# Ternary weights by a clip and two ScalarE passes, and a new order of instructions around attention

**Trace summary.** One profiled execution on the slowest core, in us unless ns is written; L12 is line 12 of the kernel. 1 busy time (PEld: TensorE's weight loads), 2 busy tenths in 40 slices (PEclk: granted clock), 3 DMA queues, 4 the chain that ended last, 5 costly groups with the idle time before them and its releaser, 6 DMA issues.

```text
span 501.9 us, 7324 instructions
## 1 busy us (share of the span) xinstructions
PE 474.2 (94%) x2424; PEld 237.7 (47%) x2424; DVE 403.8 (80%) x734; ACT 248.5 (49%) x384; POOL 191.4 (38%) x207
## 2 busy tenths in 40 slices
PE   4997999999799999999999969899999999999995
PEld 3775884433455555555555524344444444444442
DVE  1378777656867999999999986799999989988782
ACT  2664997654554555444424221446544555455440
POOL 0000000000424777777778754233454443333510
PEclk9999999999999999999999988999999999999999
DMA  8996000056533889899978433033443433334433
GB/s 250 338 394 255 0 1 1 0 190 229 167 127 126 203 218 236 219 220 215 244 144 145 107 79 75 4 65 67 89 95 78 103 81 77 86 86 88 91 76 110
DMA packets 100511, 67.53 MB, mean 135 GB/s; under 512 B 76288, under 2 KB 82944, under 8 KB 99968
## 3 DMA queue, kind: packets, MB, share of 16 engines
q1 hardware_dynamic: 99792, 66.87, 50.9%
q10 hardware_dynamic: 688, 0.26, 0.2%
HBM read 45.61 MB, written 4.19 MB: 99 GB/s over the span
## 4 chain that ended last, share of the span: by engine, by line
PE 75%; DVE 13%; POOL 4%; issue 3%; ACT 2%; DMA 2%; SPq 1%; DVEq 0%; POOLq 0%; ACTq 0%
PE B L919 22%; PE B L825 11%; PE B L850 10%; PE B L941 9%; PE B L801 5%; PE B L772 5%; POOL RA L391 2%; DVE RA L1101 2%; PE B L911 2%; PE B L839 2%; PE B L757 1%; PE B L701 1%; PE B L720 1%; PE B L713 1%; DVE RA L1091 1%
## 5 line engine op out<-in xcount | busy, mean ns | idle before, releaser
L919 PE MATMUL B<-GA,RA 128*128 128x512 bf16 x512 | 116.2, 380 | 0.5 <-DMA RA<-RA 0.5
L850 PE MATMUL B<-VA,RA 128*128 128x512 f16 x384 | 88.1, 387 | 4.5 <-DVE RA L1091 4.5
L825 PE MATMUL B<-GA,RA 128*128 128x512 f16 x384 | 86.1, 379 | 2.7 <-DVE RA L1085 1.7
L391 POOL TENSOR_SCALAR RA<-RA,gam 128x1024 bf16<-128x1024 f32 x24 | 69.3, 2886 | 27.5 <-DVE RA L1101 18.8
L919 PEld LDWEIGHTS B<-GA,RA 128*128 128x128 bf16 x512 | 47.4, 98 | 60.6 <-issue 7.3
L565 ACT ACTIVATE RA<-B 128x512 f16<-128x512 f32 x32 | 17.4, 594 | 96.6 <-PE B L839 96.6
L941 PE MATMUL B<-VA 128*128 128x512 bf16 x256 | 60.0, 379 | 2.2 <-DMA VA<-VA 2.2
L850 PEld LDWEIGHTS B<-VA,RA 128*128 128x128 f16 x384 | 38.2, 100 | 48.8 <-issue 8.5
L825 PEld LDWEIGHTS B<-GA,RA 128*128 128x128 f16 x384 | 37.3, 98 | 49.1 <-issue 3.4
L650 ACT ACTIVATE GA<-B,unscale 128x512 f32<-128x512 f32 x64 | 43.2, 686 | 31.4 <-PE B L919 30.8
L1255 DVE SCALAR_TENSOR_TENSOR VA<-B,unscale,GA 128x512 f32<-128x512 f32 x64 | 47.0, 747 | 14.1 <-PE B L919 10.7
(11 more groups left out here) (126 smaller groups left out, 679.6 us busy)
## 6 DMA issues: line engine op xcount, KB each, us to landing
RA<-L_ffn_gate_w SPq DMA_DIRECT2D x16, 512.0 KB, 4.2
RA<-L_ffn_out_w SPq DMA_DIRECT2D x16, 512.0 KB, 4.0
RA<-L_ffn_val_w SPq DMA_DIRECT2D x16, 512.0 KB, 4.1
VA<-L_xattn_Wq SPq DMA_DIRECT2D x4, 1024.0 KB, 11.8
XA<-L_xattn_Wo SPq DMA_DIRECT2D x4, 1024.0 KB, 13.7
XA<-x SPq DMA_DIRECT2D x4, 1024.0 KB, 9.0
out<-XA SPq DMA_DIRECT2D x16, 256.0 KB, 2.2
VA<-L_xattn_w_kc_q SPq DMA_DIRECT2D x4, 384.0 KB, 5.6
```

What stands on the lines that cost most here:

```text
L391: pool.tensor_scalar(below, unit_p[:, i, :], gam[:, 3, m:m + 1], None, ALU.is_lt).then_inc(u_below, 1)
L825: mm = pe.matmul(B01[:, half, :], xnT[:, s, xp, m, :], GA[:, gp, m, b, 512 * half:512 * half + 512], start=(n == 0), stop=(n == 3 * DM - 1))
L850: mm = pe.matmul(B45[s][:, :], probT[:, s, pp, j, :], VA[:, b, vp, j, :], start=(j == 0 and n == 0), stop=(j == NJ - 1 and n == 2))
L919: mm = pe.matmul(bank, xqT[:, s, m, :], w[:, c // 2, m, 512 * (c % 2):512 * (c % 2) + 512], start=(first and m == 0), stop=(not first and ...
```

**Old kernel.**

| | value |
|---|---|
| median of three runs | 503.76 us |
| the profiled execution | 503.75 us, span 501.9 us |
| PE (TensorE) busy | 474.2 us, 94% |
| DVE (VectorE) busy | 403.8 us, 80% |
| ACT (ScalarE) busy | 248.5 us, 49% |
| POOL (GpSimd) busy | 191.4 us, 38% |

**Task.**

```python
q_hk = (layernorm(x) @ Wq.T).reshape(b, s, H, K)            # H=16, K=128, 4x512 rows of 512
q_r = einsum(q_hk, w_kc_q, W_qr)                            # per head, 64 wide
k_r = einsum("bld,hdr->bhlr", kv_rope, W_kr)                # kv_rope: 64 context rows of 128 per batch
attn = softmax(einsum("bhsr,bhlr->bhsl", q_r, k_r))
out = einsum(attn, kv_rope, w_kc_kv).reshape(b, s, H*K) @ Wo.T
x = x + tanh(g_xattn) * out

def bit_linear(x, w, b):
    scale_x = 127 / clip(max|x| over a row, 1e-5)
    x_dq = clip(round(x * scale_x), -128, 127) / scale_x
    gamma_w = clip(mean|w|, 1e-5)
    w_dq = clip(round(w / gamma_w), -1, 1) * gamma_w       # -1, 0 or 1, times gamma_w
    return x_dq @ w_dq.T + b
h = layernorm(x)
x = x + tanh(g_ffn) * bit_linear(silu(bit_linear(h, gate)) * bit_linear(h, val), out)   # hidden 2048
```

**Patch.**

- A unit becomes ternary in three passes over 1024 elements: VectorE clips it to plus and minus gamma, ScalarE multiplies by 1/gamma and adds the rounding constant, ScalarE subtracts the constant and writes bf16. GpSimd's pass is gone. `means` computes 1/gamma in place of the two thresholds.
- The last four groups of the values matrix, not two, stand among the score halves, of tiles 0 and 1. The first loads of weight units wait for 8 groups in place of 16.
- The rows of t+1 are turned between the score halves of t. ScalarE copies them, and sums the units, ahead of the copies of the probabilities; VectorE takes the low part between the two maxima.
- At the end, VectorE normalises row tile 0 for the feed-forward layer in tile 14 and not ahead of the maxima of tile 15; ScalarE applies Silu to one column behind the last ternary unit, ahead of the two jobs left of attention.
- Loops of tile pairs are written out.

```diff
-            sp.wait_ge(v_done, H)
+            sp.wait_ge(v_done, NJ)
...
+                        if t > TB:
+                            sp.wait_ge(u_tern, 2 * (t - TB) + i - 1)
+                        load_unit(unit_p, MATS[t // TB - 1], i, t % 2, t % TB // 2, l_up)
+                        if t > TB:
+                            turn_terns(t - 1, i)
+                if t + 1 < NM * TB:
+                    load_sums(t + 1)
...
-            def below_half(n, m, i):
-
-                pool.wait_ge(l_up[i], 16 * (n // 2 + 1))
-                if n:
-                    pool.wait_ge(u_tern, n)
-                pool.tensor_scalar(below, unit_p[:, i, :], gam[:, 3, m:m + 1], None, ALU.is_lt).then_inc(u_below, 1)
...
                 act.wait_ge(l_us[i], 16 * (t + 1))
-                act.activation(unit_s[:, i, :], unit_s[:, i, :], ACT.Abs, accum_out=wsum[:, m, bass.ds(k, 1)])\
-                   .then_inc(u_sum, 1)
+                act.activation(unit_s[:, i, :], unit_s[:, i, :], ACT.Abs, accum_out=wsum[:, m, k:k + 1]).then_inc(u_sum, 1)
+
+            def tern(t, i):
+
+                n, m = 2 * (t - TB) + i, MATS[t // TB - 1]
+                act.wait_ge(u_gam, t // TB)
+                act.wait_ge(u_clip, n + 1)
+                act.activation(unit_p[:, i, :], unit_p[:, i, :], ACT.Copy, bias=ROUND, scale=gam[:, 2, m:m + 1])\
+                   .then_inc(u_round, 1)
+                act.wait_ge(u_round, n + 1)
+                if t > TB:
+                    act.wait_ge(l_t[i], 32 * (t - TB))
+                act.activation(ternary[:, i, :], unit_p[:, i, :], ACT.Copy, bias=-ROUND).then_inc(u_tern, 1)
...
+            def sums(t, s):
+
+                for i in range(2):
+                    unit_sum(t, MATS[t // TB], i, 4 * (t % TB // 2) + 2 * s + i)
+
+            def attend(t, s):
+
+                if t == NT - 1:
+                    x_integers(0, 0, 0)
+                elif t:
+                    x_high(t + 1, 1 - s)
+                if t == 1:
+                    v_high_part(NJ - 1, 1)
+                if t and t < NM * TB:
+                    sums(t, s)
+                if t:
                     prob_high(t - 1, 1 - s)
-                if last:
-                    x_integers(0, 0, 0)
-                elif old(t, 1):
-                    x_high(t + 1, 1 - s)
                 act.wait_ge(a_sub, t + 1)
                 act.activation(prob[:, s, :], prob[:, s, :], ACT.Exp, scale=scl[:, 2:3]).then_inc(a_exp, 1)
-                if isinstance(t, int) and t == 0:
-                    v_high_part(NJ - 1, 1)
-                if young(t, NT - 2):
+                if t == 0:
+                    v_high_part(NJ - 1, 0)
+                if t < NT - 2:
+                if t == 0:
+                    sums(0, 0)
+                if t >= TB:
+                    tern(t, 0)
+                    tern(t, 1)
+                if NT - 3 <= t < NT - 1:
...
+            v_high_part(NJ - 2, 0)
+            v_high_part(NJ - 2, 1)
+            for t in range(NT):
+                attend(t, t % 2)
+            act.activation(spare_act[:, :], ones[:, 0:1], ACT.Silu)
+            x_integers(1, 1, 0)
             prob_high(NT - 1, 1)
-            x_integers(1, 1, 0)
...
-                elif j < NJ - 1 or f:
+                elif j != NJ - 2 or f:
                     pe.wait_ge(v_low, 2 * (j - 1) + f + 1)
+                else:
+                    pe.wait_ge(woT_copied, H)
...
+            def attend(t, s):
+
+                b = t // TB
                 scores(t, s, b, 0)
-                if not old(t, 1):
+                if 1 <= t < NT - 1:
+                    turn_x(t + 1)
+                if t < 2:
+                    values(NJ - 2 + t, 1)
+                scores(t, s, b, 1)
+                if t:
+                    turn_prob(t - 1, 1 - s)
+                else:
                     values(NJ - 1, 0)
-                scores(t, s, b, 1)
-                if not old(t, 1):
-                    values(NJ - 1, 1)
-                else:
-                    turn_prob(t - 1, 1 - s)
-                if old(t, 1) and not last:
-                    turn_x(t + 1)
-                if old(t, 2):
-                    mix(t - 2, s, before)
+            values(NJ - 2, 0)
+            for t in range(NT):
+                attend(t, t % 2)
...
-            def tern(t, m, i):
-
-                n = 2 * (t - TB) + i
-                dve.wait_ge(u_below, n + 1)
-                if old(t, TB + 1):
-                    dve.wait_ge(l_t[i], 32 * (t - TB))
-                dve.scalar_tensor_tensor(out=ternary[:, i, :], in0=unit_p[:, i, :], scalar=gam[:, 2, m:m + 1],
-                                         in1=below, op0=ALU.is_gt, op1=ALU.subtract).then_inc(u_tern, 1)
+            def clip(t, i):
+
+                m = MATS[t // TB - 1]
+                dve.wait_ge(l_up[i], 16 * (t - TB + 1))
+                dve.tensor_scalar(unit_p[:, i, :], unit_p[:, i, :], gam[:, 1, m:m + 1], gam[:, 3, m:m + 1], ALU.min, ALU.max)\
+                   .then_inc(u_clip, 1)
...
+                if t >= 3:
                     add(t - 3, 1 - s)
-                tern_before(t, s, b)
-                if not young(t, NT - 2):
+                if t >= NT - 2:
                     bias_rest(t - NT + 2)
-                if not young(t, NT - 1):
-                    dve.wait_ge(a_xT, NT)
-                    for part in range(5):
-                        x_norm(0, 0, part)
-                    x_unscale(0, 0)
                 p = prob[:, s, :].rearrange("p (h l) -> p h l", h=H)
...
                     if half == 0:
-                        if not old(t, 1):
-                            v_low_part(NJ - 1, 0)
-                        if b and isinstance(t, int) and t % TB == 0:
+                        if b and t % TB == 0:
                             means(b - 1)
-                        if young(t, NT - 2):
+                        if 1 <= t < NT - 1:
+                            x_low(t + 1, 1 - s)
+                        if t < NT - 2:
                             stats(t + 2, s)
+                        elif t == NT - 2:
+                            dve.wait_ge(a_xn, NT)
+                            for k in range(2):
+                                for part in range(3):
+                                    x_stats(k, k, part)
+                        if t == 0:
+                            v_low_part(NJ - 2, 1)
+                        if t == 1:
+                            v_low_part(NJ - 1, 1)
...
-                if b:
-                    tern(t, MATS[b - 1], 0)
-                if old(t, 1):
+                if t:
                     prob_low(t - 1, 1 - s)
-                    if young(t, NT - 1):
-                        x_low(t + 1, 1 - s)
-                else:
-                    v_low_part(NJ - 1, 1)
+                if t >= TB:
+                    clip(t, 0)
                 dve.wait_ge(a_exp, t + 1)
                 dve.tensor_reduce(ssum[:, s, :], p, X, ALU.add).then_inc(a_sum, 1)
...
-                if isinstance(t, int) and t == NT - 2:
-                    for k in range(2):
-                        for part in range(3):
-                            x_stats(k, k, part)
+                if t == 0:
+                    v_low_part(NJ - 1, 0)
+                if t >= TB:
+                    clip(t, 1)
+                if t == NT - 2:
+                    dve.wait_ge(a_xT, NT)
+                    for part in range(5):
+                        x_norm(0, 0, part)
+                    x_unscale(0, 0)
...
-                link(dve.tensor_scalar(g[:, 2, :], g[:, 1, :], 0.5, None, ALU.mult))
-                dve.tensor_scalar(g[:, 3, :], g[:, 1, :], -0.5, None, ALU.mult).then_inc(u_gam, 1)
+                link(dve.tensor_scalar(g[:, 3, :], g[:, 1, :], -1.0, None, ALU.mult))
+                dve.reciprocal(g[:, 2, :], g[:, 1, :]).then_inc(u_gam, 1)
```

More of the change, by code:

```diff
@@ L102, in build @@
         unit_p = raf[:, 6144:8192].rearrange("p (s n) -> p s n", s=2)
-        below = raf[:, 8192:8704].bitcast(BF16)
         ternary = raf[:, 8704:9728].bitcast(BF16).rearrange("p (s n) -> p s n", s=2)
@@ L154, in build @@
         spare = sb("spare", [P, 1], F32)
+        spare_act = sb("spare_act", [P, 1], F32)
         below1 = sb("below1", [P, 1], F32)
@@ L205, in build @@
         u_sum, u_gsum, u_gam = sem("u_sum"), sem("u_gsum"), sem("u_gam")
-        u_below, u_tern = sem("u_below"), sem("u_tern")
+        u_clip, u_round, u_tern = sem("u_clip"), sem("u_round"), sem("u_tern")
         l_t = [sem(f"l_t{i}") for i in range(2)]
@@ L235, in v_bank @@
         def v_bank(j, f):
-            return (B4B5 if j == NJ - 1 else B01, B23)[f]
+            return (B4B5 if j >= NJ - 2 else B01, B23)[f]
         def pairs(eng, lo, hi, step):
@@ L290, in turn_unit, with load_sums, turn_terns @@
                     sp.dma_start_transpose(out=dst, in_=ternary[:, i, 512 * a:512 * a + 512]).then_inc(l_t[i], 16)
[L292 to L295, removed]
-                    for i in range(2):
```

(118 more changed lines are left out.)

**Effect.** About level: a run takes 0.35% less time than it did.

| | before | after |
|---|---|---|
| median, us | 503.77 (20 runs, 501.67 to 504.80) | 502.09 (20 runs, 499.28 to 502.92) |
| ratio to before | | 0.9965, 95% interval 0.9953 to 0.9978 |
| span of the profiled execution, us | 501.9 | 500.3 |
| PE / DVE / ACT / POOL busy, us | 474.2 / 403.8 / 248.5 / 191.4 | 474.5 / 381.1 / 302.3 / 123.4 |

The kernel is 1.7 us faster, where 6.9 us was forecast. ScalarE took on 54 us of work, GpSimd lost 68 and VectorE 23.

The account below looks back on a forecast made before the run. The prediction took TensorE to bound the middle of attention, so time comes from the two ends: 503.8 - 3 (start) - 3 (end) - 0.9 (Silu table load) = 496.9 us, range 492.5 to 501.5.

Parts of the forecast that it names:

- TensorE bounds the middle, and work moved there is worth nothing while the others fit: Middle of attention: TensorE never idles, about 11.7 us a tile; moving work among engines that stay below that gains nothing.
- A ScalarE pass of 1.05 us: Attention tiles: ScalarE gets four more passes of about 1.05 us each, rising from some 6.2 to 10.4 us a tile.
- Slower by ScalarE's waits for the clips: Eight attention tiles: waits adding 2.5 us to ScalarE make each 12.9 us, costing 10 us, total 507; chance of slower 0.05.
- 3 us at the start: Start of attention: TensorE idles 4.35 us in all; two more value groups and earlier turning of rows win 3 us back.
- The wait ahead of mix 14 goes: End of attention: the new order removes TensorE's 4.46 us idle before tile 14's product of probabilities and values.
- The gate is 6.2 us behind the last ternary unit: End of attention: tile 0's transposed rows, queued behind the last ternary unit, landed 6.2 us after it, at 308.91 us.
- The last unit is ready at 299 to 300 us on the clock of before, so that the gate comes 3 us earlier: End of attention: last ternary unit ready at 299 to 300 us, before 302.68; only about 3 of 7 us come back.
- The idle time moves behind mix 14, perhaps with its lower clock: End of attention: TensorE's idle time moves behind tile 14's product of probabilities and values, perhaps with the lower clock; no separate size.
- 0.9 us from the Silu table: End of attention: the Silu table load of 1.28 us leaves the chain, winning 0.9 us.

**Why the prediction was wrong.**

The forecast was 496.9 us (492.5 to 501.5): 3 us back at the start of attention, 3 at its end, 0.9 from the Silu table. The time is 502.09 us, 1.7 below before, 0.6 past the upper bound.

**Main cause.** The end of attention gave nothing and cost 2.6 us. In both kernels the feed-forward stage cannot start before the integer rows of tile 0 (its first row tile, normalised and rounded) have been turned by two DMAs, and those stand in SyncE's queue behind the four of the last two ternary units. Their landing is called the gate here. The rows were ready at 288.6 us, and it came at 305.3. The new order brought TensorE to the gate 8.8 us earlier than before; the gate itself moved by 3.6, nearly all of it the start's gain. The difference became 5.63 us of idle time, and TensorE then ran for a while at half clock, at a cost of 2.84 us. So of the 5.6 us between the forecast for the end (3 won) and the outcome (2.6 lost), 2.8 are a gate that did not come earlier, and 2.8 the half clock, which the sum left out. With those two DMAs alone put first in the queue of the kernel after, it took 495.7 us, 6.4 less. There the stage's first product started at 299.64 us, while the DMAs of the last ternary units were still being issued: it needs the rows and not those units. In the kernel before the same move left the time at 503.0 against 503.1 us.

Point by point:

- *TensorE bounds the middle, and work moved there is worth nothing while the others fit.* Right for this kernel: from the mix of tile 0 (its probabilities times the values) to that of tile 12 a tile takes 11.7 us, with no wait. ScalarE was put at 10.4 us of 11.7 a tile; it is busy 12.5 to 13.2 us of each 15 in the tiles that have both jobs, or some 10.0 of 11.7 (from 170 to 245 us); before it was 5.6 there, where 6.2 was taken. But "worth nothing" was too general: with the old ternary form in the new order the kernel took 519.9 us, since GpSimd's second comparison then delays the probabilities of ten tiles by 11.2 us in all.
- *A ScalarE pass of 1.05 us.* Nearly right: the two passes take 1148 and 1057 ns. The Trainium skill, "ScalarE: Activation LUTs", section "What ACT_TABLE_LOAD costs", gives 186 ns and 0.833 ns an element, and about 93 ns more for an operand held per partition; the estimate by it is 1039 and 1132 ns, and the trace agrees within 2%.
- *Slower by ScalarE's waits for the clips.* Did not happen: between 155 and 290 us it idled 0.8 us in all for VectorE's clips and 0.7 ahead of its own second passes.
- *3 us at the start.* Right: mix 0 starts 3.42 us earlier, of which 0.33 was there before any changed instruction, so 3.1; the three waits of 4.35 us in all became four of 1.60. With the value groups alone put back it started 3.53 us later (0.88 of it from before the changed instructions) and the kernel took 503.9 us.
- *The wait ahead of mix 14 goes.* Right for the most part: 4.46 us became 1.41, and its matmuls took 5.34 us, not 7.93.
- *The gate is 6.2 us behind the last ternary unit.* Nearly right: 6.55 us (298.76 to 305.31). But for 0.2 us of them the queue was still issuing the DMAs of the unit before it, ready at 296.42, and it never paused after: bringing only the last unit forward would have won 0.2 us at most.
- *The last unit is ready at 299 to 300 us on the clock of before, so that the gate comes 3 us earlier.* This step failed. Less the 3 us of the start, that is 296 to 297; it was ready at 298.76. The scores of tile 15 were done at 285.6 us, but VectorE came to their maxima only at 289.63, 4.1 us later, behind the rows of tile 0 (one of their steps took 2.13 us beside GpSimd), the residual sum and the bias; from these maxima on, the chain of waits runs through the units to the gate. Before, that delay was 4.5 us (288.86 to 293.37). The change moves the rows to the end of tile 14, but in VectorE's order that is still ahead of the maxima of tile 15. This is read from the chain of waits; no run moved these steps. So the gate moved by 0.2 us beyond the start's gain, not by 3.
- *The idle time moves behind mix 14, perhaps with its lower clock.* The mechanism was foreseen, but the clock had no term in the sum. Before, the half clock lay ahead of the gate and was free: with matmuls that keep TensorE busy put into that wait of the kernel before, mix 14 took 5.34 us in place of 7.93, but the wait at the gate grew from 0.45 to 3.04 us and the time did not fall. After, it lies behind the gate: with such matmuls in the kernel after, the time fell by 2.2 us to 499.85.
- *0.9 us from the Silu table.* Right: the lead grows from 0.80 to 1.71 us where the second bias rows follow the first Silu results (318.33 against 320.04 us).

The sum as measured in the traces: 3.42 at the start (with the 0.33), 0.19 at the gate, -2.81 behind it, 0.91 by the table, 1.71 in all; the medians differ by 1.68.

The Trainium skill, "TensorE: Matmul & The Clock Gate", section "Part 1: The HAM clock gate (the "warmup" mystery)", says that an idle array falls to 1.2 GHz and rises again once it is busy. The traces agree: the granted clock was 0.50 (the level of 1.2 GHz) after 4.46 us of idle time in the kernel before, 0.72 as the mean of 305 to 316 us after 5.63 us in the kernel after, and 1.00 there with the wait filled or taken away. The Trainium skill, "DMA: Bandwidth & Descriptors", section "Anatomy of one DMA — SWDGE (gpsimd) path", says that a DMA engine never waits on a semaphore, the sequencer that issues it does; the queue here behaves so: rows ready at 288.6 us were issued at 301.60, behind two waits for units that they do not need.

**What to carry to other kernels.**

Before pricing time won on the busiest engine, find the next gate behind it and ask what moves that gate; here the DMAs it needs waited behind others that it does not. In a queue that works in order, put what is ready and urgent ahead of what must still be waited for, and price that move together with the reordering: the reordering alone gave 1.7 us, the move alone 0.1, both together 7.8 (503.5 to 495.7). Idle time of 4.46 and of 5.63 us ahead of a stretch of matmuls also lowered their clock here, but it cost time only where no later wait absorbed it; so place the wait, and do not only count it.

**What the runs showed of the hardware that was not expected.**

- A VectorE step over 512 elements took 2.13 us while GpSimd multiplied the probabilities (2.39 us), and a similar one 0.53 us when GpSimd was free. In the kernel before, one and the same step (line 1136) took 0.53 us at 291.11 us with GpSimd idle and 2.12 us beside GpSimd. The kernel after:

```profile
283.37 2.39 POOL L398 TENSOR_TENSOR RA<-RA,rsum 128x1024 f32<-128x1024 f32 x1 [4.85 <-DVE rsum L1184]
283.93 2.13 DVE L1123 TENSOR_SCALAR RA<-XA,mv,rs 128x512 f32<-128x512 f32 x1
...
287.19 0.53 DVE L1135 TENSOR_SCALAR RA<-RA,am 128x512 f32<-128x512 f32 x1
```

The kernel before:

```profile
291.11 0.53 DVE L1136 TENSOR_SCALAR RA<-XA,mv,rs 128x512 f32<-128x512 f32 x1
...
301.48 2.96 POOL L407 TENSOR_TENSOR RA<-RA,rsum 128x1024 f32<-128x1024 f32 x1
...
302.60 2.12 DVE L1136 TENSOR_SCALAR RA<-XA,mv,rs 128x512 f32<-128x512 f32 x1
```

- The issue of one transposing DMA holds SyncE's queue for 1.2 to 1.3 us, so that four which nobody yet needs put 5.2 us (296.44 to 301.60) in front of the two that are needed.
- Waits of TensorE of 1.79 us (the kernel after with the rows first in the queue) and of 3.04 us (the kernel before with extra matmuls ahead of mix 14) were followed by matmuls at full clock. But with the old ternary form in the new order one of 2.36 us was followed by 24 matmuls in 7.03 us (granted clock 0.89 from 290 to 305 us), so the length of the last wait alone does not tell.
